# ScalarE takes the last piece of a load's statistics, and the last weighted sum is made in two halves of rows

## What was changed

At the start: bn_stats no longer reads the fifth piece (4 rows, 512 values on each partition). ScalarE sums it (Identity) and sums its squares about the shift (Square), each scaled and with the accumulator; one more TensorE product brings these sums to the same PSUM columns, and VectorE's product is added to it. The shift is made early, after the first piece, and ScalarE scales it once. At the end: the last step's nine taps are run for rows 0 and 1 of both strips into one pair of banks, then for rows 2 and 3 into another; VectorE adds x to each half when it is there, and each half is stored with two transfers by SyncE and two by ScalarE.

```diff
@@ -87,6 +87,8 @@
 X_PIECES = [(0, 16), (16, 32), (32, 48), (48, 60), (60, 64)]
 STAT_ROWS = 4
+DVE_PIXELS = X_PIECES[-1][0] * W0
+ACT_PIXELS = ROWS * W0 - DVE_PIXELS
@@ -150,7 +152,7 @@
     uses += [(DIST, 0, 0, 0), (SUM, STEPS - 3, 0, SUM_AT), (SUM, STEPS - 2, 0, other)]
     uses += [(GROUP, STEPS - 1, g, (last, 0, SUM_AT)[g % 3]) for g in range(GROUPS)]
-    return uses + [(LAST, 0, 0, last), (SUM, STEPS - 1, 0, 0)]
+    return uses + [(LAST, 0, 0, last), (SUM, STEPS - 1, 0, 0), (SUM, STEPS - 1, 1, SUM_AT)]
@@ -247,7 +249,7 @@
 OFFS_LOADS = 16 * 2
 X1_LOADS = 16 * 2 * (2 * 2 * 2 + 1)
-OUT_STORES = 16 * (2 * 2 * STEPS + 2)
+OUT_STORES = 16 * (2 * 2 * (STEPS - 1) + 2 * 2 * 2 + 2)
@@ -317,6 +319,7 @@
         picks = m("picks", [P, 3, CH])
         shift = m("shift", [P, 4])
+        act_sums = m("act_sums", [P, 2])
         zeros = m("zeros", [P, TERMS * PAIR_W])
@@ -477,6 +480,8 @@
         dec1_added = sem("dec1_added")
         shift_made = sem("shift_made")
+        shift_scaled = sem("shift_scaled")
+        act_summed = sem("act_summed")
         squared_rows = sem("squared_rows")
@@ -856,6 +861,14 @@
                 dst = offs[CH * h:CH * h + HALF_K, :, first:first + HALF_STRIPS, :].rearrange("c r s x -> c r (s x)")
                 eng.dma_start(dst, src).then_inc(offs_in[b], 16)
+
+        def store_half(eng, t, half):
+
+            first = STEP_ROWS * (STEPS - 1) + PS * t - 1 + PS // 2 * half
+            at = BANK // 2 * t + BANK // 4 * half
+            for h in range(2):
+                src = outt[HI if h ^ t else LO, STEPS - 1, at:at + BANK // 4].rearrange("c (r x) -> c r x", x=HALF_W)
+                eng.dma_start(out[:, first:first + PS // 2, HALF_W * h:HALF_W * h + HALF_W], src).then_inc(out_done, 16)
@@ -932,8 +945,9 @@
             for h in range(2):
                 sp.dma_start(out[:, OWN - 1, HALF_W * h:HALF_W * h + HALF_W], outl[CH * h:CH * h + CH]).then_inc(out_done, 16)
-            sp.wait_ge(strip_sum, STEPS + 1)
-            store_strip(sp, STEPS - 1, 0)
+            for half in range(2):
+                sp.wait_ge(strip_sum, STEPS + 1 + half)
+                store_half(sp, 0, half)
             sp.wait_ge(out_done, OUT_STORES)
@@ -964,7 +978,7 @@
                 pe.wait_ge(stat_cols, n)
-                pe.matmul(psum[:, STAT_BANK, 0:cols], gmats[:], gn[:, 0:cols], start=True, stop=True).then_inc(stat_sum, 1)
+                pe.matmul(psum[:, STAT_BANK, 0:cols], gmats[:], gn[:, 0:cols], start=n != 2, stop=True).then_inc(stat_sum, 1)
@@ -1323,6 +1337,8 @@
             pe.wait_ge(x_in[2], 16)
             keep_busy(IDLE_AT_START)
+            pe.wait_ge(act_summed, 1)
+            pe.matmul(psum[:, STAT_BANK, 0:2], gmats[:], act_sums[:], start=True, stop=False)
             group_sums(2, 2)
@@ -1504,6 +1520,29 @@
                 mm.then_inc(edge_made, 1)
+            def weigh_half(k, half):
+
+                ky, kx = divmod(k, K)
+                if k == 0:
+                    pair_free(SUM, STEPS - 1, half)
+                at = pair_at(SUM, STEPS - 1, half)
+                q0 = PS // 2 * half
+                for t in range(2):
+                    here, above = val_slot(2 * (STEPS - 1) + t), val_slot(2 * (STEPS - 1) + t - 1)
+                    row = q0 + ky - 2
+                    if row == -1:
+                        runs = [(q0, 1, val[:, above, PS * k + PS - 1, kx:kx + HALF_W]), (q0 + 1, 1, val[:, here, PS * k, kx:kx + HALF_W])]
+                    else:
+                        slot, row = (here, row) if row >= 0 else (above, PS + row)
+                        runs = [(q0, 2, val[:, slot, PS * k + row:PS * k + row + 2, kx:kx + HALF_W])]
+                    for n, (q, rows, samples) in enumerate(runs):
+                        for h, part in enumerate((LO, HI)):
+                            to = psum[HI if h ^ t else LO, at + t, HALF_W * q:HALF_W * (q + rows)]
+                            mm = pe.matmul(to, wdefs[part, k, :], samples[part], start=k == 0 and n == 0, stop=k == TAPS - 1,
+                                           skip_group_check=True)
+                if k == TAPS - 1:
+                    mm.then_inc(strip_conv, 1)
+
             def weigh(s, k):
@@ -1583,8 +1622,9 @@
                     weigh(STEPS - 2, k)
                 weigh_last()
-                for k in range(TAPS):
-                    weigh(STEPS - 1, k)
+                for half in range(2):
+                    for k in range(TAPS):
+                        weigh_half(k, half)
@@ -1800,8 +1840,15 @@
             act.activation(gn[:, 19:20], zeros[:, 0:1], ACT.Sqrt)
+            act.wait_ge(shift_made, 1)
+            act.activation(shift[:, 1:2], shift[:, 0:1], ACT.Copy, scale=DVE_PIXELS ** -0.5).then_inc(shift_scaled, 1)
             act.wait_ge(x_in[-1], 16)
             act.dma_start(w4s[:, 1:], w4[:, 1:]).then_inc(w4_in[1], 16)
+            act.wait_ge(shift_scaled, 1)
+            last_x = x_raw[:, X_PIECES[-1][0]:].rearrange("p r x -> p (r x)")
+            act.activation(mid[:, 0, 0:ACT_PIXELS], last_x, IDENT, scale=1.0 / DVE_PIXELS, accum_out=act_sums[:, 0:1])
+            act.activation(mid[:, 1, 0:ACT_PIXELS], last_x, ACT.Square, bias=shift[:, 1:2],
+                           scale=DVE_PIXELS ** -0.5, accum_out=act_sums[:, 1:2]).then_inc(act_summed, 1)
             root(0)
@@ -1913,9 +1960,10 @@
                 if not group_by_dve(STEPS - 1, g):
                     take_group(STEPS - 1, g)
-            act.wait_ge(strip_sum, STEPS + 1)
-            settled(act)
-            store_strip(act, STEPS - 1, 1)
+            for half in range(2):
+                act.wait_ge(strip_sum, STEPS + 1 + half)
+                settled(act)
+                store_half(act, 1, half)
@@ -2165,7 +2213,7 @@
                 take_lot(t, lot, dve.tensor_copy).then_inc(turn_dve, 1)
-            for q, (r0, r1) in enumerate(X_PIECES):
+            for q, (r0, r1) in enumerate(X_PIECES[:-1]):
                 dve.wait_ge(x_in[q], 16)
@@ -2174,13 +2222,13 @@
                     aggregate(r1 // STAT_ROWS)
                     dve.tensor_copy(gn[:, 0:1], mv[:, 0:1]).then_inc(stat_cols, 1)
-            dve.wait_ge(stats_in, len(X_PIECES))
+                    dve.wait_ge(stat_sum, 1)
+                    dve.tensor_scalar(shift[:, 0:1], psum[:, STAT_BANK, 0:1], -1.0, None, ALU.mult).then_inc(shift_made, 1)
+            dve.wait_ge(stats_in, len(X_PIECES) - 1)
             settled(dve)
-            aggregate(16)
-            dve.wait_ge(stat_sum, 1)
-            dve.tensor_scalar(shift[:, 0:1], psum[:, STAT_BANK, 0:1], -1.0, None, ALU.mult).then_inc(shift_made, 1)
+            aggregate(DVE_PIXELS // (STAT_ROWS * W0))
             first_moments()
-            group_stats(0, 1.0)
+            group_stats(0, DVE_PIXELS / (DVE_PIXELS + ACT_PIXELS))
             dve.wait_ge(gn_ready, 1)
@@ -2287,10 +2335,20 @@
             def step_result(s):
-                dve.wait_ge(strip_conv, s + 1 if s < STEPS - 1 else STEPS + 1)
+                dve.wait_ge(strip_conv, s + 1)
                 rows = x1t[:, STEP_ROWS * s:STEP_ROWS * (s + 1), :].rearrange("p (t r) x -> p t (r x)", t=2)
                 dve.tensor_tensor(outt[:, s].rearrange("p (t f) -> p t f", t=2), psum[:, sum_at(s):sum_at(s) + 2, 0:BANK // 2], rows, ALU.add
                                   ).then_inc(strip_sum, 1)
+
+            def last_half(half):
+
+                dve.wait_ge(strip_conv, STEPS + 1 + half)
+                part, at = slice(BANK // 4 * half, BANK // 4 * (half + 1)), pair_at(SUM, STEPS - 1, half)
+                first = STEP_ROWS * (STEPS - 1) + PS // 2 * half
+                rows = x1t[:, first:first + PS + PS // 2, :].rearrange("p r x -> p (r x)")
+                rows = view(rows[:, 0:1], (PS * HALF_W, 2), (1, BANK // 4))
+                of = outt[:, STEPS - 1].rearrange("p (t f) -> p t f", t=2)[:, :, part]
+                dve.tensor_tensor(of, psum[:, at:at + 2, part], rows, ALU.add).then_inc(strip_sum, 1)
@@ -2332,7 +2390,8 @@
                 step_result(STEPS - 2)
                 last_row()
-                step_result(STEPS - 1)
+                for half in range(2):
+                    last_half(half)
@@ -2397,7 +2456,7 @@
                     dve.tensor_tensor(result(g_out), psum[0:CH, 3, :], result(g_x1), ALU.add).then_inc(g_sum, 1)
-            dve.wait_ge(strip_sum, STEPS + 1)
+            dve.wait_ge(strip_sum, STEPS + 2)
             wanted = dve.value_load(flag[0:1, 0:1], min_val=0, max_val=1)
```

## The program it belongs to

```python
def _gn(v, G=32, eps=1e-05):              # groups of two channels, over the whole image
    g = v.reshape(B_, G, C_ // G, H_, W_)
    m = jnp.mean(g, axis=(2, 3, 4), keepdims=True)
    s = jnp.var(g, axis=(2, 3, 4), keepdims=True)
    return ((g - m) / jnp.sqrt(s + eps)).reshape(v.shape)
...
def _deform_conv(x, offsets, w_def, stride, pad):   # 3x3 taps at learned places
...
    val = bilinear samples of x at each tap's place   # [B, C, 9, Ho, Wo]
    return jnp.einsum('bckhw,ock->bohw', val, w_def.reshape(Cout, C, K2))
...
x = x + _L0_conv_ref(_gn(x), ...)     # residual network: 128, 64, 32 pixels wide and back
x = x + _L1_conv_ref(_gn(x), w_off, b_off, w_def)
```

## The kernel as it stood

| what | before |
|---|---|
| median of 3 runs (lowest to highest) | 406.46 us (403.62 to 406.78) |
| profiled execution, its own time | 404.29 us |
| its span, slowest core | 402.5 us (cores 400.6 to 402.5) |
| busy PE, DVE, ACT, POOL | 88%, 72%, 42%, 18% of the span |
| DMA x_raw<-x, share of the chain of waits | 4% |
| PE L1536 (the weighing), share of the chain | 3% |
| ScalarE, 128x1024 from PSUM to mid (L1668) | 1019 ns each |
| ScalarE, reading its accumulator (L1757) | 188 ns each |

### Its profile

The page is one execution under the profiler, slowest core; times in us unless marked ns, Lnnn a source line. Parts: engine busy times, 40 slices in busy tenths (PEclk is TensorE's granted clock), DMA queues, the critical chain, the costliest instruction groups (busy, mean ns, idle before and its releaser), DMA issues.

```text
span 402.5 us, 12952 instructions; the slowest of 8 cores (400.6 to 402.5 us)
## 1 busy us (share of the span) xinstructions
PE 353.9 (88%) x5748; PEld 258.2 (64%) x5748; DVE 289.6 (72%) x402; ACT 167.1 (42%) x231; POOL 72.1 (18%) x74
## 2 busy tenths in 40 slices
PE   0479999999999999999999999886999477888994
PEld 0347666667756875577777898763546266876793
DVE  1789977679999766684325877948789977498760
ACT  1054334215325342153314435222665768386920
POOL 0400398070016000500400000800000210060000
PEclk9998999999999999999999999999999579599999
DMA  7820000910000000039000000200013210001012
GB/s 204 265 88 2 2 2 2 275 52 2 2 2 2 2 2 2 2 99 315 7 2 2 3 2 3 65 6 0 3 26 87 65 26 3 3 3 28 4 29 61
DMA packets 13265, 17.62 MB, mean 44 GB/s; under 512 B 9626, under 2 KB 11002, under 8 KB 12184
## 3 DMA queue, kind: packets, MB, share of 16 engines
q1 hardware_dynamic: 11953, 15.16, 12.8%
q10 hardware_dynamic: 1255, 1.60, 1.3%
HBM read 14.18 MB, written 1.49 MB: 39 GB/s over the span
## 4 chain that ended last, share of the span: by engine, by line
PE 72%; DVE 10%; ACT 6%; issue 5%; DMA 5%; SPq 1%; POOL 1%; ACTq 0%; DVEq 0%; POOLq 0%
PE psum L982 41%; PE psum L1110 8%; PE psum L1045 4%; DMA x_raw<-x 4%; PE psum L1536 3%; PE psum L1092 3%; PE psum L1471 3%; ACT dist L1863 2%; PE psum L1311 2%; PE psum L1217 1%; DVE xm L2129 1%; PE psum L1364 1%; DVE stats L2171 1%; DVE win L801 1%; ACT xm L1644 1%
## 5 line engine op out<-in xcount | busy, mean ns | idle before, releaser
L982 PE MATMUL psum<-terms,u 64*64 64x512 f32 (+2 forms) x1792 | 168.1, 528 | 2.2 <-issue 1.2
L982 PEld LDWEIGHTS psum<-terms,u 64*64 64x64 f32 x1792 | 107.7, 134 | 52.5 <-issue 39.9
L2025 DVE TENSOR_TENSOR psum<-mid,psum 128x1024 f32<-128x1024 f32 x16 | 19.7, 1230 | 30.5 <-PE psum L982 30.5
L1863 ACT ACTIVATE dist<-psum 128x1024 f32<-128x1024 f32 x36 | 36.5, 1034 | 7.5 <-PE psum L1437 5.7
L2019 DVE TENSOR_TENSOR terms<-sm 128x1024 f32<-128x1024 f32 x32 | 39.5, 1290 | 0.0
L2019 DVE TENSOR_TENSOR terms<-xm 128x1024 f32<-128x1024 f32 x32 | 38.5, 1294 | 0.1
L1678 ACT ACTIVATE sm<-psum 128x1024 f32<-128x1024 f32 x16 | 19.1, 1195 | 41.2 <-PE psum L982 41.2
L1684 ACT ACTIVATE xm<-xm 128x2048 f32<-128x2048 f32 x8 | 15.4, 1920 | 49.9 <-DVE xm L2036 49.9
L1110 PE MATMUL psum<-half_terms,u 64*64 64x256 f32 (+1 forms) x576 | 34.8, 374 | 0.4 <-ACT half_cross L1729 0.4
L1110 PEld LDWEIGHTS psum<-half_terms,u 64*64 64x64 f32 x576 | 29.1, 133 | 4.1 <-issue 2.9
L2263 DVE TENSOR_SCALAR dist<-dist 128x2048 f32<-128x2048 f32 (+1 forms) x20 | 23.6, 1182 | 6.6 <-ACT dist L1863 6.5
(11 more groups left out here) (188 smaller groups left out, 486.5 us busy)
## 6 DMA issues: line engine op xcount, KB each, us to landing
raw<-x SPq DMA_DIRECT2D x4, 1024.0 KB, 12.2
x_raw<-x SPq DMA_DIRECT2D x3, 1024.0 KB, 12.1
w3s<-w SPq DMA_DIRECT2D x1, 2304.0 KB, 10.6
x1t<-own_raw SPq DMA_DIRECT2D x16, 64.0 KB, 2.4
w4s<-w ACTq DMA_DIRECT2D x1, 864.0 KB, 5.6
x_raw<-x SPq DMA_DIRECT2D x1, 768.0 KB, 16.3
out<-outt SPq DMA_DIRECT2D x12, 64.0 KB, 2.2
woffs<-woff SPq DMA_DIRECT2D x1, 576.0 KB, 10.5
```

Of the source, the lines that this page charges most:

```text
L982: mm = pe.matmul(to[out_part, region, PAIR_W * k:PAIR_W * (k + n_rows)], u4[part, i, v, ky, :], of, start=start, stop=not start, skip_grou ...
L1863: act.activation(dist_at(s, (n,)).rearrange("p n b a f -> p (n b) (a f)"), psum[:, at:at + 2, :], ACT.Abs).then_inc(dist_abs, 1)
L2025: dve.tensor_tensor(odd_banks(n), m2, m3, ALU.subtract).then_inc(minus_made, 1)
```

## Timing with the edit

New time over old: 1.0062, so slower.

| what | before | with the change |
|---|---|---|
| median of 27 runs each | 404.56 us | 408.23 us |
| ratio, 95% interval | 1 | 1.0062 [1.0044, 1.008] |
| profiled execution, its own time | 404.29 us | 406.84 us |
| span, slowest core (all cores) | 402.5 us (400.6 to 402.5) | 405.0 us (398.9 to 405.0) |

The kernel became slower by 0.62%, which is 2.5 us of 404.56.

What follows compares the result with a forecast made beforehand. The prediction took the chain's two ends to decide, leaving the 370 us between them alone: -0.5 us at the start and +1.4 us at the end make about +0.9 us (0.2%); it stated 406.6 us, range 403.9 to 408.4.

Steps and rivals of the forecast that it cites:

- The sign: Whole kernel: slower, by about 0.9 us or 0.2%, counted as no change within 1% (chance 0.93).
- The start: Statistics at the kernel's start: one bn_stats (0.6 us) and the shift (0.16 us) leave the chain; about 0.5 us gained.
- the zeros: TensorE at the start: its zeros end at 21.86 us, limiting how much of 0.8 us the group product gains.
- The weighing in halves: Last step's weighing: 168 records at about 37 ns take 6.2 us instead of 4.20 us, 2.0 us more.
- short records stop paying by column: Last weighing: shorter records do not get cheaper with fewer columns; 144-column samples took 39 ns, so about 37 ns each.
- The last addition: VectorE at the kernel's end: its last addition falls from 0.69 to about 0.4 us.
- The last stores: Kernel's end: last stores half as large, estimated at 0.3 us; their issue, 1.36 us for two, stays.
- as the first half's stores are issued before: Store queues at the end: first half's stores already issued, so the last issue stays 1.36 us for two.
- the end: Last step's weighing, addition and stores together: the kernel's end comes 1.4 us later.

Runs made afterwards that it cites:

- the start alone: The changed kernel with the last weighing, its addition and its stores whole as before, so only the start is changed; ratio 0.9983 to the kernel before, 0.7 us faster.
- the end alone: The changed kernel with the start put back as before, the last step still weighed, added and stored in halves; ratio 1.0052 to the kernel before.

## Afterwards

### Why the prediction held on the whole and missed in its terms

The forecast was no change within 1%, 0.9 us slower, in a range of 403.9 to 408.4 us. The median of 408.23 us lies just inside its upper edge (the executions that the ratio counts have a median of 407.02), and the measured loss is 0.62%, 2.5 us, nearly three times the forecast one. The sign was right, in part by luck: a cost of 2.0 us that came only to a third stood in for one of 1.7 us that was missing. Nor was the stated 406.6 us the sum: the median of before as it was then known, 406.46 us, and 0.9 make 407.4. The main cause of the loss is that SyncE comes late to the last stores, as the last of the terms shows:

- **The start, forecast 0.5 us gained.** The mechanism was right: ScalarE's two passes end ahead of VectorE's aggregation and hold nobody, and the zeros that TensorE multiplies while it waits hold the group product beyond VectorE on some cores, as forecast: on four of eight with the start alone, on three with the whole change. On a core where the zeros ended in time, the gain was 0.6 us for the bn_stats and 0.23 us for the shift. With the start alone the kernel took 0.9983 [0.9969, 0.9998] of the time before, 0.7 us less.
- **The weighing in halves, forecast 2.0 us more.** Mis-sized: up to the last addition it cost 0.64 us in the mean of the cores. The step was that short records stop paying by column, at 37 ns each. The trace with the change shows 122 records in 3.09 us, 25 ns each, so they run nearly at the rate of their columns. The reading of the 96 records of before, 44 ns for 256 columns, was off too: the row names only the first form, and half of them have 192 or 64, so that the mean is 192. The 168 have 128 or 64 and 110 in the mean, and the sum of columns is 18,432 in both. Two cores ran all 168 in 4.4 and 4.6 us, where the 96 took 4.2, and reached the last addition after 4.1 and 4.3 us, about the time of before (4.14 in the mean). The other six lose 0.6 to 1.2 us, most of it by one break of 0.29 to 0.84 us after the 125th record, with no wait shown. I had taken 39 ns from records of 144 columns in another stage; what held those is not shown.
- **The last addition, forecast 0.3 us less.** Right: 0.42 us in place of 0.69.
- **The last stores, forecast 0.3 us less, their issue unchanged.** Wrong in its sign, and the main cause of the measured loss: the stores cost 1.67 us more. From the start of the last addition to the end the changed kernel needs 6.80 us in the mean of the cores where the kernel before needs 5.40, though the addition itself is 0.27 us shorter. With the last step stored in whole strips again and all else of the change kept, that stretch is 5.55 us and the whole kernel 1.001 of the time before, in place of 1.0062. The failed step was "as the first half's stores are issued before": they are not. On the slowest core SyncE has just issued four transfers of the step before and two of the last row, gets to the first half's stores 1.87 us after that half is added, needs 3.65 us for the two of them, and begins the second half's 2.86 us after its addition. In the mean of the cores the last store is issued 3.12 us behind the addition's end, before 1.16, and lands 2.84 us after its issue, before 2.78. Without the first half's stores the stretch is 5.34 us, without those of the step before it is 5.13 us.

By terms, the end was forecast as 2.0 - 0.3 - 0.3 = 1.4 us and measured as 0.64 - 0.27 + 1.67 = 2.04 us. The kernel before with its last four stores merely cut in eight takes 1.0051 of the time, and so shows what more and smaller stores cost by themselves: the same bytes, 2.1 us. From the addition to the end it is 1.97 us in the mean of the cores: the last issue begins 1.4 us later, its transfer takes 0.9 us longer to land, and 0.4 us less lie between the landing and the end.

SyncE and ScalarE issue side by side here, and SyncE's row of issues decided. The Trainium skill, in "DMA: Bandwidth & Descriptors", section "Issuing engines are not separate DMA queues", says that transfers begun on several engines run on the same 16 DMA engines, and that this only saves the time to initiate them, "which is usually small relative to the DMA itself". The first part fits the long issues that come on both queues at once here, which no run traces to the engines behind them; the second does not hold here: at the end of this kernel an issue took 0.6 to 2.06 us, and the transfer landed 3.2 us (median, SyncE) after the issue's start.

What stays open: the sum of the parts, 0.9983 for the start and 1.0052 for the end, makes 1.0035, 1.4 us, and the whole change measured 1.0062 [1.0044, 1.008], 2.5 us; the intervals leave room for both, and the experiments don't say whether something is added when both are there. A part of what is lost on the slowest core stands in no mean of the cores: the end in halves takes 10.1 to 12.8 us from core to core, where it took 9.2 to 9.8, and with the end alone the spans grew by 2.0 us in the mean of the cores but by 2.5 us on the slowest. Nor is it shown what makes an issue long, and it was not tried whether the loss goes when ScalarE stores some of the step before.

### What to carry to other kernels

Before the end of a kernel is cut finer so that stores begin earlier, look at the queue that is to issue them: count what it still has to issue at that moment, at 0.6 to 2 us each here, and what the last transfers then wait for. More and smaller transfers of the same bytes cost time by themselves when they are the last thing. A rate taken from another stage's records need not hold for these: the weighing's own rate by columns would have said nothing more, and 0.64 us was measured, where the other stage's rate said 2.0. And read the forms of the records before dividing, as a row names only the first.

### What was not expected of the hardware

- **A break at a fixed place in TensorE's program.** With the whole change TensorE pauses with 43 of the 168 weighing records to go on 6 of 8 cores; with the end alone, whose program has one product (two records) less ahead of it, with 41 to go on all 8. The pauses last 0.23 to 1.12 us in the five profiled runs that weigh in halves, and the releaser is always "issue". So it moved with the number of instructions before it. The kernel before ends its weighing after 96 records without a pause. That this is the loading of the program is my reading. The packets fit it: on every core a 16 KB transfer of the kind that the profile calls "instruction" (queue q8) runs during the weighing, and in all 37 pauses TensorE goes on 1.2 to 1.6 us after that transfer's end, whether the pause is long (core 4 of the changed kernel: transfer 390.62 to 392.06, TensorE on at 393.45 after 0.84 us) or short (core 5: 389.72 to 390.79, on at 392.02 after 0.29 us). On the three cores without a pause it had ended 1.2 to 1.5 us ahead of the record at that place, just in time. No run moved that transfer by itself, so the cause is not shown.
- **The cores differ in the middle by more than this change is worth.** Windows of two cores of the changed kernel's profiled run (columns: length, busy us of PE, PEld, DVE, ACT, POOL, then granted clock, DMA share, GB/s), core 0 and then core 2:
```profile
24.00:40.00 16.00, 13.83 (x114) 9.46 (x116) 15.29 (x13) 9.45 (x9) 0.28 (x1) 0.89 0.01 2
...
300.00:345.00 45.00, 32.23 (x1027) 23.61 (x1025) 36.34 (x51) 28.73 (x38) 3.18 (x3) 0.83 0.18 43
345.00:390.00 45.00, 40.52 (x1239) 35.36 (x1235) 33.75 (x31) 31.00 (x43) 6.96 (x4) 0.94 0.07 15
```
```profile
24.00:40.00 16.00, 13.82 (x126) 9.73 (x128) 15.63 (x16) 9.50 (x9) 0.28 (x1) 1.00 0.01 4
...
300.00:345.00 45.00, 34.16 (x1086) 26.86 (x1090) 37.05 (x50) 30.30 (x45) 3.50 (x3) 0.77 0.17 41
345.00:390.00 45.00, 40.04 (x1254) 34.99 (x1250) 34.47 (x35) 29.27 (x36) 6.95 (x4) 1.00 0.07 15
```
Core 0 was granted 0.89 of the 2.4 GHz in the window from 24 to 40 us, in which its convolutions begin, where core 2 had all of it, and took 368.2 us from its first norming to the last row against 364.6. Such a dip came on cores 5 and 6 of the kernel before as well, which took 367.8 and 367.3 us, where core 4 without it took 368.0. So the dip alone does not make the slowest core, and what does is not shown.
